# Cached attention with VectorE's program written out: no loop, waits on constants, the wait for the mask at a batch's first unit

## What was changed

`lowest` loses the increment of `dve_passed`, and waits for the mask only at a batch's first unit. The loop over the middle 30 pairs becomes a loop of the program that writes them out, so every wait of stage 2's DVE list compares with a constant. What DVE computes, and in which order, stays. PE's, ACT's, POOL's and SP's lists stay.

```diff
-        dve_passed = hold(nc.semaphore("dve_passed"))
...
             def lowest(n, k, b):
 
+                if k % HK == 0:
+                    dve.wait_ge(reach_done, b * 2 + 3)
                 dve.wait_ge(scores_done, n + 1)
-                dve.wait_ge(reach_done, b * 2 + 3)
-                dve.sem_inc(dve_passed)
                 dve.tensor_tensor_reduce(masked[:, k % 2, :], ps_scores[:, k % 2, LOW:LOW + KEYS], reach[:, k // HK, :],
...
-                if k % G == 0 and not (isinstance(grp, int) and grp < 4):
+                if k % G == 0 and grp >= 4:
                     dve.wait_ge(pv_done, grp - 3)
...
-            pair_of(0, True, False)
-            with dve.Fori(1, LAST) as i:
-                pair_of(i, False, False)
-            pair_of(LAST, False, True)
+            for i in range(LAST + 1):
+                pair_of(i, i == 0, i == LAST)
```

## What the kernel has to compute

```python
kc = k_cache[block_table].reshape(bsz, L, HK, D)          # L = 16 * 32 cached keys
k_all = jnp.concatenate([kc, k], axis=1)                  # and 32 of its own
valid_c = jnp.arange(L)[None, :] < cache_seqlens[:, None]
valid = jnp.concatenate([valid_c, jnp.ones((bsz, seqlen), dtype=bool)], axis=1)
scores = jnp.einsum('bqhd,bkhd->bhqk', q, k_all) * SCALE
scores = jnp.where(valid[:, None, None, :], scores, -1e+30)
probs = jax.nn.softmax(scores, axis=-1)
o = jnp.einsum('bhqk,bkhd->bqhd', probs, v_all)
```

## Baseline

| | us |
|---|---|
| median of 3 runs (3058.16 to 3058.66) | 3058.29 |
| the profiled execution, its own time | 3060.11 |
| its span, first to last instruction | 3058.6 |
| PE busy over the span | 3002.1 |
| DVE busy over the span | 1811.0 |
| PE idle before scores, until DVE's `shift`, in 628.41 to 1640.20 us | 26.5 |

### One profiled run, no edit

The page is one execution under the profiler, slowest core; times in us unless marked ns, Lnnn a source line. Parts: engine busy times, 40 slices in busy tenths (PEclk is TensorE's granted clock), DMA queues, the critical chain, the costliest instruction groups (busy, mean ns, idle before and its releaser), DMA issues.

```text
span 3058.6 us, 91714 instructions
## 1 busy us (share of the span) xinstructions
PE 3002.1 (98%) x36256; PEld 2325.2 (76%) x36256; DVE 1811.0 (59%) x3587; ACT 1555.8 (51%) x2949; POOL 605.4 (20%) x1462
## 2 busy tenths in 40 slices
PE   8999999899999999999999999999999999999999
PEld 7777778666666666666667888888888888888887
DVE  5777779477777777777776444441333333544445
ACT  6666655377777777777776222221433334322221
POOL 0000001355454454554542000000000000200000
PEclk9999999999999999999999999999999999999999
DMA  5333335666666666666667434412333333743311
GB/s 166 112 97 119 102 110 155 185 210 205 211 208 209 207 210 209 211 205 212 204 210 229 129 110 123 124 72 100 97 104 104 104 107 97 241 149 110 110 41 56
DMA packets 506613, 456.02 MB, mean 149 GB/s; under 512 B 33985, under 2 KB 470593, under 8 KB 501698
## 3 DMA queue, kind: packets, MB, share of 16 engines
q1 hardware_dynamic: 470402, 354.41, 38.7%
q0 software_dynamic: 35904, 96.85, 9.5%
HBM read 321.03 MB, written 130.02 MB: 147 GB/s over the span
## 4 chain that ended last, share of the span: by engine, by line
PE 76%; issue 2%; DVE 1%; DMA 1%; ACT 0%; DVEq 0%; SPq 0%
PE ps_o L1012 17%; PE ps_scores L996 15%; PE s_ps L58 8%; PE s_ps L60 8%; PE s_ps L59 8%; PE s_ps_proj L58 5%; PE s_ps_proj L59 5%; PE s_ps_proj L60 5%; PE s_ps_o L1536 1%; PE s_ps_scores L1512 1%; PE yv_ps L58 1%; PE yv_ps L60 1%; PE yv_ps L59 1%; DVE masked L944 1%; PE s_ps L1711 0%
## 5 line engine op out<-in xcount | busy, mean ns | idle before, releaser
L996 PE MATMUL ps_scores<-k_slot,q_slot 128*32 128x288 f32 (+1 forms) x8192 | 528.4, 397 | 36.2 <-DVE shift L944 30.1
L1012 PEld LDWEIGHTS ps_o<-weights_t,v_all 32*128 32x128 f32 x17408 | 499.5, 187 | 57.9 <-issue 31.8
L944 DVE CUSTOM_DVE_ANT_0 masked<-ps_scores,reach,scale_now 128x544 f32<-128x544 f32 x512 | 390.8, 763 | 256.8 <-PE ps_scores L996 251.3
L1012 PE MATMUL ps_o<-weights_t,v_all 32*128 32x128 f32 x17408 | 525.1, 273 | 4.4 <-issue 2.7
L996 PEld LDWEIGHTS ps_scores<-k_slot,q_slot 128*32 128x32 f32 x8192 | 232.4, 110 | 287.0 <-DVE shift L944 123.8
L898 ACT ACTIVATE probs<-masked,shift 128x544 f32<-128x544 f32 x512 | 381.5, 745 | 130.4 <-DVE shift L944 119.2
L957 DVE STREAM_TRANSPOSE weights_t<-probs 128x544 f32<-128x544 f32 x512 | 376.9, 742 | 11.0 <-ACT probs L903 2.0
L903 ACT ACTIVATE probs<-probs,inv 128x544 f32<-128x544 f32 x512 | 376.3, 735 | 0.0
L1095 ACT ACTIVATE s_h_hi<-s_h_raw 128x2048 fp32r<-128x2048 f32 x64 | 122.7, 1918 | 486.4 <-PE s_ps L60 481.2
L84 POOL COPY k_slot<-k_pool 128x256 f32 x1024 | 354.8, 406 | 21.0 <-issue 20.5
L58 PE MATMUL s_ps_proj<-y_hi,s_w_hi 128*128 128x512 f32 x640 | 253.3, 396 | 0.0
(11 more groups left out here) (202 smaller groups left out, 4668.4 us busy)
## 6 DMA issues: line engine op xcount, KB each, us to landing
v_all<-vpool_in SPq DMA_DIRECT2D x1024, 128.0 KB, 2.8
qT_scratch<-k_pool SPq DMA_DIRECT2D x32, 1024.0 KB, 5.1
q_slot<-qT_scratch POOLq DMA_DIRECT2D x64, 512.0 KB, 3.6
oT_scratch<-o_t POOLq DMA_DIRECT2D x128, 256.0 KB, 5.0
s_h_raw<-oT_scratch SPq DMA_DIRECT2D x32, 1024.0 KB, 5.8
aT_scratch<-s_o_t SPq DMA_DIRECT2D x32, 1024.0 KB, 5.7
s_h_raw<-aT_scratch SPq DMA_DIRECT2D x32, 1024.0 KB, 5.9
w_raw<-w_in SPq DMA_DIRECT2D x11, 1024.0 KB, 7.8
```

The costliest lines, as they stand in the source:

```text
L944: dve.tensor_tensor_reduce(masked[:, k % 2, :], ps_scores[:, k % 2, LOW:LOW + KEYS], reach[:, k // HK, :], scale_now[:, k // HK, k % HK:k ...
L996: m = pe.matmul(ps_scores[q * S:(q + 1) * S, k % 2, cols], q_slots[j][:, head, r * S:(r + 1) * S], k_slots[j][:, pages, head * PSIZE:(head ...
L1012: m = pe.matmul(ps_o[:, q, 0:GS], v_all[rows, j, t, e * D:(e + 1) * D], weights_t[rows, g, :, t * S:(t + 1) * S], start=t == 0, stop=t == NPP)
```

## On the chip

Faster: a run takes 0.61% less time than it did.

| | us | ratio to before, 95% interval |
|---|---|---|
| before, 4 runs (3058.16 to 3059.72) | 3058.47 | |
| changed kernel, 4 runs (3037.20 to 3045.31) | 3038.82 | 0.9939 (0.9922 to 0.9956) |
| profiled execution, before and after | 3060.11 and 3038.10 | |

The kernel became 19.7 us faster; the forecast was 17.9, its range 3034 to 3050. In the profiled executions stage 2's multiplies last from 599 to 1647 us instead of 598 to 1670 (the last product with v before ends at 1669.7, not at the 1659 given above), so the gain lies in that stage.

The account below looks back on a forecast made before the run. PE bounds the kernel (busy 3002 of 3058.6 us), so only its idle time can go: 10.8 (odd groups) + 6.6 (even) + 0.5 (first and last pair) = 17.9 us; 3058.3 - 17.9 = 3040.4 us, range 3034 to 3050.

Parts of the forecast that it names:

- The bound: Stage 2: PE waits 26.5 us for DVE's `shift`; unit 2's start moves one to one with DVE's start.
- Odd groups: Hand-over from PE to DVE at unit 0 falls from 0.25 to 0.07 us: 60 x 0.18 = 10.8 us.
- Even groups: Hand-over from PE to DVE at unit 0 falls from 0.33 to 0.22 us: 60 x 0.11 = 6.6 us.
- The 0.5 us that the sum gave to the first and last pair: Odd groups of stage 2's first and last pair that wait the same way gain 3 x 0.18 = 0.5 us.
- Rival 1: DVE's custom instruction keeps its start-up behind the semaphore; gain only 10 to 13 us, say 3048 us; chance 0.18.
- Rival 2: PE's unit 3 takes the wait over, tied to unit 1's `lowest`; 6 us, 3052 us; chance 0.07.
- Rival 3: Fetching DVE's longer list stalls it at 16 blocks; loses 32 us, wins 18, 3072 us; chance 0.05.
- One check: In the changed kernel's timeline, PE's idle time ended by `shift` should fall from 26.5 to about 9 us.
- The 0.06 us of the earlier trace rows: Extra cost of an event-semaphore instruction ahead of an ordinary instruction, from starts 0.04 and 0.10 us after one PE end.

Follow-up runs that it names:

- increment_kept: The changed kernel with the increment of dve_passed left in; 3053.32 us, ratio 0.9980 to the kernel before.
- event_in_every_group: The changed kernel with the wait for the mask at the first unit of every group, odd ones too; 3044.89 us, ratio 0.9952 to the kernel before.
- unroll_alone: The kernel before with its loop written out, nothing else; 3056.04 us, ratio 0.9992 to the kernel before.
- mask_first: The changed kernel with a batch's first unit's two waits swapped, so the custom instruction itself waits for the scores; 3028.97 us, ratio 0.9907 to the kernel before.
- mask_every_unit: The changed kernel with the mask's wait at every unit, the scores' wait standing first in the code; 3031.04 us, ratio 0.9915 to the kernel before.

## Review

### Why the prediction was right

The bound held: PE's wait for `shift` between units 1 and 2, and in it the hand-over from PE to DVE, was where the time lay. Its steps:

- **Odd groups: right to a hundredth.** 0.07 us were taken, from DVE's other instruction behind multiplies of that shape, and 0.069 came: 0.18 us a group, 10.9 us over the loop's 60.
- **Even groups: the term that was too small.** 0.22 us were taken, 0.179 came, a gain of 0.15 instead of 0.11. The step that failed began with the 0.25 us of two waits and an increment and took off the 0.03 us by which the instruction's own rows differ. That was right for the second wait (0.050 against 0.021 us), but the increment, which goes too, stood at nothing: the prediction let it hide in DVE's slack, and in this place it lies on the path. increment_kept and event_in_every_group show its price, 0.05 us (0.23 against 0.18), behind the instruction's own length. Together with a start of the product that now takes 1.03 us in all groups instead of 1.05 in every second even one, even periods fell by 0.15 and 0.17 us in turn: 9.6 us, where 6.6 stood in the sum.
- The two make 20.5 us; the measured 19.7 lies beside it, and the interval (13 to 24 us) holds both and the 17.9. In the profiled pair the stretch of groups 4 to 123 is 24.4 us shorter: the trace of before has 6.2 us of single late groups in it (over 0.1 us above the median of their kind), the one after 2.2. Whether that belongs to the change is open: the five traces with 0.07 us in the odd groups have 1.6 to 2.4 us of them, before, unroll_alone, increment_kept and event_in_every_group 3.8 to 6.2. The 0.5 us that the sum gave to the first and last pair did not show: in this pair of traces the rest of stage 2 took 0.8 us longer.
- **Rival 1 fell,** and with it what the Trainium skill's "Vector Engine (DVE) Microarchitecture Reference" says in section 1.2, read as a price: with its own wait the custom instruction starts as soon as an ordinary one. What the Trainium skill's "Perfetto Trace Analysis" says of DVE and Act instructions, decoded first and waiting in a queue after, agrees with the 0.069 us.
- **Rival 2 did not come:** unit 3 follows unit 2 by a median of 0.94 us in both kinds of group, and unit 1's `lowest` starts 0.07 us after its multiplies too (0.25 to 0.29 before).
- **Rival 3 exists, at a hundredth of its price:** 16 blocks more were fetched, and one stall of 0.35 us shows on PE's path.
- One check was put wrongly: PE's named idle time was to fall to 9 us and fell to 0.5, with 7.3 in all, while unit 2 is still 0.16 us late in odd and 0.27 in even groups (1.10 and 1.21 us after unit 1, against 0.94). A row's idle time leaves out the tail of the multiplies before, so it shows less than the loss. The spacing of starts was the reliable measure: mask_first shows 0.0 us there and is still 0.16 late.

### What to carry to other kernels

Between two engines that wait for each other closely, look at how the wait is carried: the wait that ends last belongs in the waiting instruction itself, others into whatever stands ahead of it, and a semaphore increment between the waits and the instruction, or the order of two waits, can push it out, though every wait still stands ahead of the same instruction in the code. An unrolled list with constants gave next to nothing by itself here (ratio 0.9992), and the number of waits cost nothing (mask_every_unit); a cheap wait in every group, on the same written-out list, gave 0.9907. Measure such a loss by the spacing of starts against an undisturbed pair, because idle times under-read it.

### What the runs showed of the hardware that was not expected

The time from PE's end of scores (as modelled) to the custom instruction's start: 0.07 us with its own wait, 0.18 behind an event-semaphore instruction with one wait, 0.23 where that also increments, 0.26 with two waits and an increment, 0.33 with a register instruction that waits ahead of it. On an ordinary instruction the event-semaphore instruction costs less. The 0.06 us of the earlier trace rows set DVE's L1149 against ACT's L1095, but L1095 by itself has them too in the trace of before: it starts 0.097 us after PE's end where an event-semaphore instruction waits for PE ahead of it, 0.037 where none does (28 times). DVE's L1151 has 0.108 (3 times) against 0.037 (56 times), so an ordinary DVE instruction pays 0.07 us and this custom one 0.11. The trace of before also held what mask_first was to show: DVE's L1297 has an event-semaphore instruction ahead that ran 5.4 us before PE's end, and starts 0.037 us after that end, as without one. With two waits and an increment the custom instruction started after 0.257 us when the scores' wait stood first in the code (unroll_alone) and after 0.215 when the mask's did (increment_kept), where the event-semaphore instruction had begun before PE's end.

Each stall of the written-out list that reaches PE's path starts `lowest` 0.35 us late, whatever the form of the wait (changed kernel, unroll_alone, increment_kept, event_in_every_group). Lists that execute the same number of DVE instructions showed four of them (unroll_alone) or none (mask_every_unit); why is open.

One thing stays open: a loop in which the custom instruction itself waits, on a register's value, was not tried. So the runs show that writing the list out gave little alone, but not whether the cheap form could be had without it.
